# An outer product accumulated onto turned keys: 128 contraction rows, 126 of them zero, in place of two

### Which function is being tuned?

```python
def _wkv(w, u, k, v):                      # k: layernorm(x), v: the context
    def step(carry, kv_t):
        p, q, o = carry
        kt, vt = kv_t
        no = jnp.maximum(o, u + kt)
        A = jnp.exp(o - no)
        E = jnp.exp(u + kt - no)
        y = (A * p + E * vt) / (A * q + E)
        no2 = jnp.maximum(w + o, kt)
        A2 = jnp.exp(w + o - no2)
        E2 = jnp.exp(kt - no2)
        return ((A2 * p + E2 * vt, A2 * q + E2, no2), y)
    ...
x = x + jnp.tanh(g_xattn[1]) * _L1_xattn_ref(64, 64, 256, L1_xattn_w, L1_xattn_u, _layernorm(x, axis=-1), ctx_2048)
```

### What does the change do?

The tiles of growth and of minus the position get 128 partitions in place of two. GpSimd clears all of growth's tile at the start; ScalarE and VectorE write its rows 0 and 1 as before. The position tile holds the position in every row. The outer product contracts over all 128 rows.

```diff
-        grow = sb("grow", [2, D], F32R)
-        pos_no = sb("pos_no", [2, S], mybir.dt.int32)
-        minus_pos = sb("minus_pos", [2, S], F32R)
+        grow = sb("grow", [P, D], F32R)
+        pos_no = sb("pos_no", [P, S], mybir.dt.int32)
+        minus_pos = sb("minus_pos", [P, S], F32R)
...
-                    nc.tensor.matmul(bank[:], grow[:, h * P:(h + 1) * P], minus_pos[:].unsqueeze(1).broadcast_to([2, NS, S]),
+                    nc.tensor.matmul(bank[:], grow[:, h * P:(h + 1) * P], minus_pos[:].unsqueeze(1).broadcast_to([P, NS, S]),
                                      start=False, stop=True, skip_group_check=True).then_inc(full, 1)
...
-                    nc.scalar.activation(grow[:], grow_raw, ACT.Copy).then_inc(grow_high, 1)
+                    act.wait_ge(grow_zero, 1)
+                    nc.scalar.activation(grow[0:2], grow_raw, ACT.Copy).then_inc(grow_high, 1)
...
             nc.gpsimd.memset(ones[:], 1.0)
+            nc.gpsimd.memset(grow[:].bitcast(F32), 0.0).then_inc(grow_zero, 1)
             nc.gpsimd.memset(minus_half[:], -0.5)
...
-                nc.vector.tensor_tensor(grow_rest, grow_raw, grow[:].bitcast(F32), ALU.subtract).then_inc(chan_chain, 1)
+                nc.vector.tensor_tensor(grow_rest, grow_raw, grow[0:2].bitcast(F32), ALU.subtract).then_inc(chan_chain, 1)
...
-                nc.vector.scalar_tensor_tensor(grow[:], grow_rest, ident[0:2, 1:2], grow_raw, ALU.mult, ALU.add).then_inc(grow_set, 1)
+                nc.vector.scalar_tensor_tensor(grow[0:2], grow_rest, ident[0:2, 1:2], grow_raw, ALU.mult, ALU.add).then_inc(grow_set, 1)
```

More of the change, by code:

```diff
@@ L264, in build @@
             sem("za_h_set"), sem("zm_h_set"), sem("smax_set"), sem("nsmax_set"), sem("rinv_set"), sem("rgain_set"), sem("vw_set"))
-        chan_chain, chan_exp, chan_set, grow_high, grow_set, pos_zero, pos_set = (
-            sem("chan_chain"), sem("chan_exp"), sem("chan_set"), sem("grow_high"), sem("grow_set"), sem("pos_zero"), sem("pos_set"))
+        chan_chain, chan_exp, chan_set, grow_high, grow_set, pos_zero, pos_set, grow_zero = (
+            sem("chan_chain"), sem("chan_exp"), sem("chan_set"), sem("grow_high"), sem("grow_set"), sem("pos_zero"), sem("pos_set"), sem("grow_zero"))
         q_done, p_done, ev_set, num_set, den_set, dinv_set, yw_set = (
@@ L1297, in fade_rows @@
                 dve.wait_ge(grow_high, 1)
-                nc.vector.tensor_tensor(grow_rest, grow_raw, grow[:].bitcast(F32), ALU.subtract).then_inc(chan_chain, 1)
+                nc.vector.tensor_tensor(grow_rest, grow_raw, grow[0:2].bitcast(F32), ALU.subtract).then_inc(chan_chain, 1)
                 dve.wait_ge(chan_chain, 4)
-                nc.vector.tensor_scalar(grow_raw, grow[:].bitcast(F32), ident[0:2, 0:1], None, ALU.mult).then_inc(chan_chain, 1)
+                nc.vector.tensor_scalar(grow_raw, grow[0:2].bitcast(F32), ident[0:2, 0:1], None, ALU.mult).then_inc(chan_chain, 1)
                 dve.wait_ge(chan_chain, 5)
-                nc.vector.scalar_tensor_tensor(grow[:], grow_rest, ident[0:2, 1:2], grow_raw, ALU.mult, ALU.add).then_inc(grow_set, 1)
+                nc.vector.scalar_tensor_tensor(grow[0:2], grow_rest, ident[0:2, 1:2], grow_raw, ALU.mult, ALU.add).then_inc(grow_set, 1)
             def scan_slots():
```

### What does the profiler show before the change?

One profiled execution on the slowest core, in us unless ns is written; L12 is line 12 of the kernel. 1 busy time (PEld: TensorE's weight loads), 2 busy tenths in 40 slices (PEclk: granted clock), 3 DMA queues, 4 the chain that ended last, 5 costly groups with the idle time before them and its releaser, 6 DMA issues.

```text
span 737.7 us, 13112 instructions
## 1 busy us (share of the span) xinstructions
PE 705.8 (96%) x4612; PEld 589.3 (80%) x4612; DVE 513.0 (70%) x982; ACT 361.5 (49%) x693; POOL 331.1 (45%) x345
## 2 busy tenths in 40 slices
PE   7998978999999999999999999999999999998996
PEld 6776767888878888788878888787878888787785
DVE  3878396766877478774877478874777569698432
ACT  5665626643465535644365535653456444633331
POOL 2014204634537165443538155452647245376354
PEclk9999999999999999999999999999999999999999
DMA  8240000211212011110022011110012001021121
GB/s 294 80 129 0 1 30 1 73 30 29 68 34 66 9 43 58 62 39 21 24 74 68 14 43 57 58 43 14 28 57 79 21 31 40 7 66 44 59 62 52
DMA packets 31875, 37.04 MB, mean 50 GB/s; under 512 B 2958, under 2 KB 23140, under 8 KB 31844
## 3 DMA queue, kind: packets, MB, share of 16 engines
q1 hardware_dynamic: 31844, 36.63, 16.2%
HBM read 32.30 MB, written 4.33 MB: 50 GB/s over the span
## 4 chain that ended last, share of the span: by engine, by line
PE 72%; DVE 6%; POOL 4%; issue 3%; ACT 1%; POOLq 0%; DVEq 0%; ACTq 0%
PE gate_ps L494 18%; PE sums L494 17%; PE up_ps L494 16%; PE transit L494 7%; PE transit L486 3%; PE transit L571 3%; POOL hid_l L1177 2%; POOL act_sb L1186 2%; PE transit L581 2%; PE transit L601 2%; DVE wk L1462 1%; PE transit L625 1%; PE transit L612 1%; PE transit L517 1%; ACT hid_h L975 1%
## 5 line engine op out<-in xcount | busy, mean ns | idle before, releaser
L1177 POOL TENSOR_TENSOR hid_l<-act_sb,hid_h 128x512 fp32r<-128x512 f32 x120 | 163.8, 1365 | 202.1 <-ACT hid_h L975 201.8
L1427 DVE SCALAR_TENSOR_TENSOR act_sb<-act_sb,gate_ps 128x512 f32<-128x512 f32 (+1 forms) x128 | 86.7, 677 | 109.7 <-ACT act_sb L957 109.5
L975 ACT ACTIVATE hid_h<-act_sb 128x512 fp32r<-128x512 f32 (+1 forms) x128 | 80.2, 627 | 104.8 <-POOL act_sb L1186 76.2
L1186 POOL TENSOR_TENSOR act_sb<-act_sb,late 128x512 f32<-128x512 f32 x64 | 95.3, 1489 | 63.1 <-DVE act_sb L1429 58.7
L494 PE MATMUL sums<-down_h,hid_h 128*128 128x256 f32 x320 | 92.0, 287 | 3.8 <-POOL hid_l L1177 3.8
L494 PE MATMUL sums<-down_l,hid_h 128*128 128x256 f32 x320 | 90.2, 282 | 0.0
L494 PE MATMUL sums<-down_h,hid_l 128*128 128x256 f32 x320 | 90.2, 282 | 0.0
L1429 DVE TENSOR_TENSOR act_sb<-act_sb,up_ps 128x512 f32<-128x512 f32 x120 | 82.4, 687 | 4.1
L957 ACT ACTIVATE act_sb<-gate_ps 128x512 f32<-128x512 f32 x80 | 47.2, 590 | 73.8 <-PE up_ps L494 64.8
L494 PEld LDWEIGHTS sums<-down_h,hid_h 128*128 128x128 f32 x320 | 60.6, 189 | 10.3 <-issue 6.9
L494 PEld LDWEIGHTS sums<-down_l,hid_h 128*128 128x128 f32 x320 | 60.7, 190 | 2.0
(11 more groups left out here) (202 smaller groups left out, 1628.7 us busy)
## 6 DMA issues: line engine op xcount, KB each, us to landing
late<-combine_rows SPq DMA_DIRECT2D x64, 256.0 KB, 3.2
ctx_tok<-in_ctx SPq DMA_DIRECT2D x8, 512.0 KB, 4.0
xa<-in_x SPq DMA_DIRECT2D x7, 512.0 KB, 3.4
out_x<-late SPq DMA_DIRECT2D x7, 512.0 KB, 3.1
wk<-in_L_ffn_w SPq DMA_DIRECT2D x2, 682.0 KB
late<-in_L_ffn_w_down SPq DMA_DIRECT2D x1, 1024.0 KB, 7.7
wk<-in_L_ffn_w_gate SPq DMA_DIRECT2D x2, 512.0 KB, 4.5
wk<-in_L_ffn_w_up SPq DMA_DIRECT2D x2, 512.0 KB, 4.8
```

The lines of the kernel that those rows point to most:

```text
L975: nc.scalar.activation(hid_h[0:n, pos], act_sb[0:n, pos], ACT.Copy).then_inc(hid_h_set, 1)
L1177: nc.gpsimd.tensor_tensor(hid_l[:, pos], act_sb[:, pos], hid_h[:, pos].bitcast(F32), ALU.subtract).then_inc(hid_l_set, 1)
L1186: nc.gpsimd.tensor_tensor(act_sb[:, pos], act_sb[:, pos], comb_sb[:, pos], ALU.mult).then_inc(weighted, 1)
L1427: nc.vector.scalar_tensor_tensor(mine, mine, 1.0, gate_ps[pos][0:hidden_rows(chunk)], ALU.add, ALU.mult).then_inc(gated_one, 1)
```

### How long did it take before?

| | |
|---|---|
| time, median of 3 (lowest to highest) | 742.1 us (740.68 to 743.64) |
| profiled execution: own time / span | 739.49 / 737.7 us |
| busy share: PE / weight load / VectorE / ScalarE / GpSimd | 96 / 80 / 70 / 49 / 45 % |
| chain that ended last: PE / DVE / POOL / ACT | 72 / 6 / 4 / 1 % |
| granted TensorE clock, mean | 0.999 |
| outer product L519: count, median of one | 16, 489 ns |
| idle of the weight loads just before them | 2.7 us in all |

### What was expected?

TensorE was taken to bound the kernel where the change acts. 0.735 us a pair gave 5.9 us at most; 4.4 for six blocks plus half of 1.5 made about 5.1, taken as 4.8: 737.3 us, range 735.3 to 742.0.

### What happened to the run time?

Run time went down by 0.71%.

The kernel after takes 736.46 us, the median of six runs (735.32 to 739.25), beside 742.21 us for the kernel before in the same runs: a ratio of 0.9929 with a 95% interval of 0.9909 to 0.9949, thus 5.75 us or 0.7% faster. The forecast was 737.3 us.

The account below looks back on a forecast made before the run.

Parts of the forecast that it names:

- the excess: Around a block's two-row outer products in middle turns: extra delay, read as the cost of changing rows in use and back.
- the 0.735 us per pair: Per block: 2 x (0.42 - 0.23) for outer products, (0.59 - 0.435) for transposes, (1.60 - 1.40) for the gate chunk.
- Six pairs: Six of eight blocks, in middle turns where PE is the chain: full gain claimed, 4.4 us.
- the two other pairs: Blocks in the second and closing turn: other engines' waits may swallow part, so half of their 1.5 us counted.
- the 0.3 us taken off for later waits on GpSimd: A little may be lost to later GpSimd waits, so about 5.1 us was taken as 4.8.
- The strongest rival: Excess comes from adding fp32r products onto a bank transposes just wrote, whatever the rows; stays 742.1 us; within 0.5%: 0.29.
- The side costs: At the start, clearing growth costs about 0.3 us on GpSimd and holds PE's first work; nothing reaches the end.
- The wait of 0.44 us for weights: PE's wait for a weight transfer after its first work, claimed to occur anyway and so hide the clearing's delay.

### Why was the prediction right?

**The cause, stated outright.** A matmul that contracts over two or 64 of the 128 rows, standing between matmuls that use all of them, leaves TensorE idle ahead of its weight load (0.17 us) and ahead of the next one (0.24 us), where full-size neighbours overlap without idle; and TensorE was the limit where these stood. Other counts under 64 were not run. With 128 rows the kernel took 736.46 us in place of 742.21. With every other part of the change kept and the matmul set back to two rows it took 740.71 (ratio to the kernel before 0.9997), with 64 rows 740.76, with 65 rows 736.1. The Trainium skill, TensorEngine Tiling (Array Packing), Key Properties, says that changing the tiling mode drains TensorE, and Tiling Modes counts 64 and 32 rows as modes of their own. The step between 64 and 65 rows, from 0.42 to 0.23 us in the chain, agrees with it. That the idle is such a drain is the page's reading; the runs show the idle and the boundary.

The prediction read the excess as the cost of changing the number of rows in use and back. That was right in size and in place but too wide: with 65 rows the number changes just as often, and nothing is lost. What counts is whether the count crosses from above 64 to 64 or below.

**The terms.** The prediction took the excess per pair (the two outer products of a block, the transposes between them and the gate chunk behind) from yardsticks elsewhere in the same trace: 0.23 us for an outer product (from a gate group of six in 1.40), 0.435 for four transposes (from eight in 0.87), 1.40 for the gate chunk. The chain after has 0.23, 0.44 and 1.40. So the 0.735 us per pair came out as 0.73 in the chain. Turn by turn, from the first of these transposes to those of the next turn, the length fell from 84.46 us (308.08 to 392.54) to 83.73 (306.99 to 390.72); in each of the five middle turns it fell by 0.72 to 0.77 us. In the changed kernel these turns took 84.38 to 84.49 us with two or 64 rows and 83.65 to 83.76 with 65.

**How much reached the end.** Six pairs in turns where TensorE is the chain were counted at 4.4 us. From the first outer product of the third turn (139.75 us before, 139.96 after) to that of the closing turn (645.06 and 640.80) the kernel after is 4.47 us faster. For the two other pairs, in the second and the closing turn, the prediction counted half of 1.5 us; they gave about 0.2. In the second turn the stretch from the first transposes to the work behind the pair is 1.95 us (79.63 to 81.58) in place of 2.13 (79.70 to 81.83). No more was saved since ScalarE had not yet freed the bank: after the first outer product the transposes now wait 0.26 us for it.

```profile
80.76 0.66 PE L517 MATMUL transit<-ident,wk 128*128 128x128 f32 x4 [0.26 <-ACT vals L904]
```

In the closing turn the work goes through VectorE's scans: TensorE passes its pair 4.70 us earlier than before, the first scan starts 4.08 us earlier, and behind TensorE's later waits for VectorE (a gate matmul at 669.61 before, 665.53 after) its lead is 4.08 us again. These two rows of the timelines show the scan, before and after:

```profile
646.69 3.81 DVE L1442 TENSOR_TENSOR_SCAN wk<-fades,wk 128x520 f32<-128x520 f32 x2
```

```profile
642.61 3.81 DVE L1444 TENSOR_TENSOR_SCAN wk<-fades,wk 128x520 f32<-128x520 f32 x2
```

**The total.** The stage and the second turn account for about 4.65 us. The profiled spans agree: they differ by 3.2 us, and by an estimate from the starts of the same matmuls in both traces the two stretches at a lower clock took 1.5 us from the kernel after, thus 4.7 without them. The medians differ by 5.75, with an interval (0.9909 to 0.9949 of 742 us, thus 3.8 to 6.8 us) that holds 4.7; from the median of 31 later executions of the kernel before, 741.29, the kernel after lies 4.8 us away. Executions of similar mean clock give 4.4 to 5.3: the five of the kernel before at 0.999 or 1.0 took 739.17 to 740.02 us, median 739.28, the four of the 65-row kernel at 1.0 took 734.28 to 735.55, median 734.89; at 0.995 the medians are 742.28 (eight) and 736.96 (four). The runs do not fix the gain more closely. So the mechanism and the six pairs of the forecast were right, and that 4.8 us was met so closely is in part luck: the half of the two odd pairs (0.7 us) was mostly not there, and the 0.3 us taken off for later waits on GpSimd, which no row supported, made up for most of it.

**The strongest rival.** That the excess came from adding fp32r products onto a bank just written by transposes is refuted: the order, the bank and the types are the same after, and the delays are gone. That a two-row matmul is slow by itself is refuted as well: with the two outer products put side by side the two took 0.66 us in the chain, not 2 x 0.42, and a middle turn was 0.3 us shorter, though that kernel's total did not move (741.94 us, ratio 1.0005): its second turn lost 0.97 us to the claiming of both banks, and its profiled execution lost the rest to a lower clock.

**The side costs.** The 0.32 us clearing on GpSimd delayed TensorE's first work by 0.26 us, and nothing of it reached the end, as forecast. The wait of 0.44 us for weights that was to hold it was too short, since the work behind it began 0.53 us later; the next wait, for the context's transfer, took up the rest.

### What carries over to other kernels?

Where TensorE is the limit, look at lone matmuls with 64 contraction rows or fewer among full ones (two and 64 were measured here): idle before their weight load and before the next one is the mark, and zero rows up to 65 or 128 removed it here, with the matmul's own duration no longer (489 and 478 ns). Where such matmuls must stay small, put them next to each other (0.35 us less a pair here), but mind what claiming their banks together delays. Price the excess by the same neighbours elsewhere in the trace, and count it only in the stages where the chain runs through TensorE.

### What did the runs show of the hardware that was not expected?

The boundary lies exactly between 64 and 65 rows; two and 64 rows cost the same 0.42 us in the chain.

Few weight columns leave the same mark, in the kernel before and after alike. Behind sixteen matmuls with 64 weight columns (L601) the next weight load has 0.39 us of idle, and the gate chunk takes 1.59 us in place of 1.40, as these rows of the kernel before show:

```profile
171.27 1.88 PE transit L601 x16
173.15 1.59 PE gate_ps L494 x6
```

Behind a lone transpose with 32 weight columns (L661) the gate chunk takes the usual 1.40 us. No run changed these matmuls, so what separates the two cases is not shown.

The clock cost more than the odd pairs could have given back. In the windows view of the kernel after, the stretch behind a gap in the closing turn shows a granted clock of 0.66 (columns: stretch, busy time of each engine, clock, DMA share, GB/s):

```profile
675.00:680.00 5.00, 2.93 (x24) 2.52 (x23) 2.35 (x5) 3.68 (x7) 3.46 (x5) 1.00 0.00 0
680.00:685.00 5.00, 5.00 (x52) 4.50 (x53) 0.61 (x2) 0.91 (x2) 2.24 (x2) 0.66 0.01 3
685.00:690.00 5.00, 5.00 (x26) 4.19 (x25) 3.84 (x22) 0.83 (x2) 0.00 (x0) 1.00 0.00 0
```

```profile
679.89 2.69 PE sums L494 x12
682.57 1.50 PE transit L625 x32
684.07 1.62 PE sums L494 x12
```

The second view is the chain of waits there: twelve matmuls take 2.69 us and the next twelve 1.62. PE had been idle for 1.21 and 0.87 us shortly before. The clock takes one of two levels, 2.4 and 1.2 GHz, and the mean of 0.66 says that part of the stretch ran at the lower. A second such stretch, 103 to 108 us, followed 2.82 us of idle in the second turn (0.66 there).

What they cost can be estimated from the starts of the same matmuls in both traces. Around the earlier stretch the kernel after goes from 0.26 us ahead of the kernel before (102.64 and 102.90) to 0.38 behind (139.60 and 139.22); around the later one its lead falls from 4.09 us (679.89 and 683.98) to 3.23 (684.00 and 687.23). That is 0.64 and 0.86, together 1.5 us.

The idle alone does not decide it: the profiled execution of the kernel before had the same idle of 2.82, 1.21 and 0.87 us and kept 1.00 in both places. The kernel with the matmul set back to two rows had the earlier stretch, at 0.68, and not the later one. Seven of the 31 later executions of the kernel before had a mean clock of 0.993, lower than the 0.995 of this profile with its two stretches, so lower clock comes without the change too. Why one execution has such a stretch and another not is not shown.
